# The end of the last group of a pre-norm block, tile by tile, with small unread products on TensorE

### What does this kernel compute?

```
# per sequence: x is 2048 x 512, f32; 16 heads of 32
h = layernorm(x)
q, k, v = split(h @ qkv_w + qkv_b)
local  = causal attention over a window of 128 keys
rq     = h @ rq_w + rq_b                       # 4 latent heads of 32
rk, rv = split(mean of h over chunks of 32 rows @ rkv_w + rkv_b)
remote = latent attention(rq, rk, rv) @ rout_w + rout_b
gate   = sigmoid(local @ gl_w + remote @ gr_w)  # one number for each head and row
mixed  = gate * local + (1 - gate) * remote
x2     = x + mixed @ out_w + out_b
n      = layernorm(x2)
out    = x2 + n @ int4(kernel) + bias + (n @ a) @ b
```

### Which lines change?

In the last group, tile 1's difference, gated sum and low part move from GpSimd to VectorE. The input rows of the last group for the residual are loaded early into `xin`, which is free by then, instead of late into `xres`, and get their bias early. For the last group VectorE normalises a tile as soon as its statistics are there, ScalarE makes the high f16 copy and VectorE the low part. TensorE turns and multiplies tile 0 and then tile 1, where it turned both and then multiplied both; LAST_RING follows. In four places `keep_warm` adds 20, 14, 12 and 12 products of 128x128 whose result nobody reads. New semaphores, which are left out below, carry the moved steps.

```diff
@@ -71,7 +71,7 @@
     ("gate", 0, -1), ("gate", 1, -1), ("yt", 1, -2), ("rep", 0, -1), ("rep", 1, -1), ("ffn", 0, -2), ("ffn", 1, -2),
     ("lt", 0, 0), ("lo", 0, 0), ("out", 0, -1), ("out", 1, -1), ("rem", 0, 0), ("rem", 1, 0), ("gate", 0, 0),
     ("rep", 0, 0), ("gate", 1, 0), ("yt", 0, -1), ("rep", 1, 0), ("ffn", 0, -1), ("out", 0, 0), ("yt", 1, -1),
-    ("out", 1, 0), ("ffn", 1, -1), ("yt", 0, 0), ("yt", 1, 0), ("ffn", 0, 0), ("ffn", 1, 0)]
+    ("out", 1, 0), ("ffn", 1, -1), ("yt", 0, 0), ("ffn", 0, 0), ("yt", 1, 0), ("ffn", 1, 0)]
 X_BY_PE = 2
 Y_BY_PE = 3
 BANKS = 4
...
@@ -500,7 +502,9 @@
 
             def last(g):
 
-                load_residual(g), load_residual(g + 1), store(g, 0), store(g, 1)
+                after(sp, xlo, GT_TILES * NG)
+                sp.dma_start(xin[:], x_dram[g]).then_inc(last_rows_in, 16)
+                load_residual(g), store(g, 0), store(g, 1)
                 for n in (1, 2):
                     store(g + n, 0), store(g + n, 1)
 
@@ -510,6 +514,11 @@
 
         @block.tensor
         def _(pe):
+
+            def keep_warm(dst, count):
+
+                for _ in range(count):
+                    pe.matmul(dst, ident16[:], ident16[:], start=True, stop=True)
 
             def turn_a():
 
@@ -762,7 +771,10 @@
                     if g == 1:
                         for n in range(PARTS["out"]):
                             pe.wait_ge(low_done["out", n], 1)
-                    after(pe, m_lo, GT_TILES * (g - 1) + j + 1)
+                    if (g, j) == (NG, 1):
+                        pe.wait_ge(last_m_lo, 1)
+                    else:
+                        after(pe, m_lo, GT_TILES * (g - 1) + j + 1)
                     ring_free(pe, g, "out", j)
                     mm = three(ring_bank(g, "out", j)[:], lambda s, k: mT[:, s, k, j * P:j * P + P],
                                lambda s, k: wout[:, s, k, :], KC)
@@ -850,9 +862,15 @@
                 scores(*at(6)), attend(*at(2)), turn(*at(4)), attend(*at(3)), latent_turn(g), attend(*at(4))
                 turn(*at(5)), latent_out(g), scores(*at(7)), project(g, 0), project(g, 1), turn(*at(6))
                 remote(g + 1, 0), remote(g + 1, 1), attend(*at(5)), attend(*at(6)), gates(g + 1, 0), turn(*at(7))
-                attend(*at(7)), gate_rows(g + 1, 0), gates(g + 1, 1), turn_y(g + 1, 0), gate_rows(g + 1, 1)
-                ffn(g + 1, 0), project(g + 1, 0), turn_y(g + 1, 1), project(g + 1, 1), ffn(g + 1, 1), turn_y(g + 2, 0)
-                turn_y(g + 2, 1), ffn(g + 2, 0), ffn(g + 2, 1)
+                keep_warm(ps_prev[:, 0:P], 20)
+                attend(*at(7)), gate_rows(g + 1, 0), gates(g + 1, 1), turn_y(g + 1, 0)
+                keep_warm(ps_prev[:, 0:P], 14)
+                gate_rows(g + 1, 1), ffn(g + 1, 0), project(g + 1, 0), turn_y(g + 1, 1), project(g + 1, 1), ffn(g + 1, 1)
+                turn_y(g + 2, 0)
+                keep_warm(ps_prev[:, 0:P], 12)
+                ffn(g + 2, 0), turn_y(g + 2, 1)
+                keep_warm(ps_prev[:, 0:P], 12)
+                ffn(g + 2, 1)
 
             run(body, last)
 
@@ -917,6 +935,12 @@
                     act.activation(yT[:, :, :, j * P:j * P + P], ring_bank(g, "yt", j)[:].bitcast(F16).rearrange(
                         "p (a k t) -> p a k t", a=2, k=KC), ACT.Copy).then_inc(ytr_out, 1)
 
+            def high_y_last(j):
+
+                act.wait_ge(xn2, GT_TILES * (NG - 1) + j + 1)
+                act.wait_ge(ytr, y_turns(NG - 2) + j + 1)
+                act.activation(ys[:, j, 0, :], x2n[:, j, :], ACT.Copy).then_inc(yhi, 1)
+
             def qk(g, n):
 
                 if is_group(g + 1):
@@ -996,7 +1020,10 @@
 
                 if is_group(g - 1):
                     t = slice(j * P, j * P + P)
-                    after(act, mix_done, GT_TILES * (g - 1) + j + 1)
+                    if (g, j) == (NG, 1):
+                        act.wait_ge(last_mix, 1)
+                    else:
+                        after(act, mix_done, GT_TILES * (g - 1) + j + 1)
                     after(act, out_mm, GT_TILES * (g - 2) + j + 1)
                     act.activation(mT[:, 0, :, t], msum[:, :, t], ACT.Copy).then_inc(m_hi, 1)
 
@@ -1095,8 +1122,8 @@
                 latent_exps(g, 1), take_prev(*at(5)), exps(*at(4)), exps(*at(5)), take_prev(*at(6)), mixed(g, 0)
                 local(g, g % 2, 0), mixed(g, 1), latent_turned(g), exps(*at(6)), take_prev(*at(7)), exps(*at(7))
                 remote(g + 1, 0), remote(g + 1, 1), gates(g + 1, 0), local(g, g % 2, 1), gates(g + 1, 1)
-                y_evicted(g + 1, 0), mixed(g + 1, 0), mixed(g + 1, 1), y_evicted(g + 1, 1), y_evicted(g + 2, 0)
-                y_evicted(g + 2, 1)
+                y_evicted(g + 1, 0), mixed(g + 1, 0), mixed(g + 1, 1), y_evicted(g + 1, 1), high_y_last(0)
+                y_evicted(g + 2, 0), high_y_last(1), y_evicted(g + 2, 1)
 
             run(body, last)
 
@@ -1149,6 +1176,11 @@
                         pool.wait_ge(rows_in, 16 * N_ROWS)
                     after(pool, xres_loaded, 16 * g)
                     pool.tensor_tensor(xres[:, j, :], xres[:, j, :], o_bias[:], ALU.add).then_inc(xres_b, 1)
+
+            def bias_last_rows(j):
+
+                pool.wait_ge(last_rows_in, 16)
+                pool.tensor_tensor(xin[:, j, :], xin[:, j, :], o_bias[:], ALU.add).then_inc(last_rows_b, 1)
 
             def split_qk(g, n):
 
@@ -1277,12 +1309,12 @@
                 bias_residual(g, 0), bias_residual(g, 1), normalise(*at(-1)), split_y(g, 0), rstd_y(g - 2, 1)
                 bias_y(g, 0), bias_y(g, 1), normalise(*at(0)), split_y(g, 1), mix(g, 0), normalise(*at(1)), mix(g, 1)
                 normalise(*at(2)), normalise(*at(3)), add_gated(g, 0), add_gated(g, 1), normalise(*at(4))
-                norm_latent(g), normalise(*at(5)), split_mix(g, 0), split_mix(g, 1), normalise(*at(6))
-                bias_y(g + 1, 0), rstd_y(g - 1, 0), bias_y(g + 1, 1), normalise(*at(7)), rstd_y(g - 1, 1)
-                mix(g + 1, 0), split_y(g + 1, 0), add_gated(g + 1, 0), mix(g + 1, 1), split_mix(g + 1, 0)
-                add_gated(g + 1, 1), split_y(g + 1, 1), split_mix(g + 1, 1), bias_residual(g + 1, 0)
-                bias_residual(g + 1, 1), bias_y(g + 2, 0), rstd_y(g, 0), rstd_y(g, 1), split_y(g + 2, 0)
-                split_y(g + 2, 1), bias_y(g + 2, 1)
+                norm_latent(g), normalise(*at(5)), split_mix(g, 0), split_mix(g, 1), bias_last_rows(0), bias_last_rows(1)
+                normalise(*at(6)), bias_y(g + 1, 0), rstd_y(g - 1, 0), bias_y(g + 1, 1), normalise(*at(7))
+                rstd_y(g - 1, 1), mix(g + 1, 0), split_y(g + 1, 0), add_gated(g + 1, 0), split_mix(g + 1, 0)
+                split_y(g + 1, 1), rstd_y(g, 0), rstd_y(g, 1)
+                pool.wait_ge(ylo, GT_TILES * NG)
+                bias_y(g + 2, 0), bias_y(g + 2, 1)
 
             run(body, last)
 
@@ -1579,9 +1611,45 @@
                     t = slice(j * P, j * P + P)
                     n = GT_TILES * (g - 1) + j + 1
                     after(dve, rep_mm, n)
-                    after(dve, dif_done, n)
+                    if (g, j) == (NG, 1):
+                        dve.wait_ge(last_dif, 1)
+                    else:
+                        after(dve, dif_done, n)
                     dve.scalar_tensor_tensor(msum[:, :, t], ring_bank(g, "rep", j)[:].rearrange("p (c t) -> p c t", c=NC),
                                              0.5, msum[:, :, t], ALU.add, ALU.mult).then_inc(gd_done, 1)
+
+            second = slice(P, 2 * P)
+
+            def mix_last():
+
+                dve.wait_ge(loc_out, GT_TILES * NG)
+                dve.wait_ge(rem_out, 2 * NG)
+                dve.wait_ge(m_lo, GT_TILES * (NG - 1))
+                dve.tensor_tensor(msum[:, :, second], loc[:, (NG - 1) % 2, :, second], rem[:, :, second],
+                                  ALU.subtract).then_inc(last_dif, 1)
+
+            def add_gated_last():
+
+                dve.wait_ge(gd_done, GT_TILES * NG)
+                dve.tensor_tensor(msum[:, :, second], msum[:, :, second], rem[:, :, second], ALU.add).then_inc(last_mix, 1)
+
+            def split_mix_last():
+
+                dve.wait_ge(m_hi, GT_TILES * NG)
+                dve.tensor_tensor(mT[:, 1, :, second], msum[:, :, second], mT[:, 0, :, second],
+                                  ALU.subtract).then_inc(last_m_lo, 1)
+
+            def norm_y_last(j):
+
+                dve.wait_ge(rstd2, GT_TILES * (NG - 1) + j + 1)
+                dve.wait_ge(ylo, GT_TILES * (NG - 2) + j + 1)
+                dve.tensor_scalar(x2n[:, j, :], x2[:, j, :], meanvar[:, 1, j, 0:1], rstd[:, 1, j:j + 1], ALU.subtract,
+                                  ALU.mult).then_inc(xn2, 1)
+
+            def split_y_last(j):
+
+                dve.wait_ge(yhi, GT_TILES * (NG - 1) + j + 1)
+                dve.tensor_tensor(ys[:, j, 1, :], x2n[:, j, :], ys[:, j, 0, :], ALU.subtract).then_inc(ylo, 1)
 
             def residual(g, j):
 
@@ -1592,9 +1660,13 @@
```

(17 more changed lines are left out.)

### What did one profiled run look like?

One profiled execution on the slowest core, in us unless ns is written; L12 is line 12 of the kernel. 1 busy time (PEld: TensorE's weight loads), 2 busy tenths in 40 slices (PEclk: granted clock), 3 DMA queues, 4 the chain that ended last, 5 costly groups with the idle time before them and its releaser, 6 DMA issues.

```text
span 445.8 us, 11729 instructions; the slowest of 8 cores (440.2 to 445.8 us)
## 1 busy us (share of the span) xinstructions
PE 396.4 (89%) x4234; PEld 279.7 (63%) x4234; DVE 388.1 (87%) x834; ACT 282.4 (63%) x992; POOL 291.5 (65%) x282
## 2 busy tenths in 40 slices
PE   0475989579989999999999999999999999799785
PEld 0363578347865886588658865787578655655432
DVE  5898869999899999899989998999898969979652
ACT  1544758967886588458845884588548863986311
POOL 3983104655787788578857885778567746856872
PEclk9997678968999999999999999999999999989799
DMA  7988301333025322642258224622342331000201
GB/s 193 291 122 227 103 4 29 79 84 97 13 61 119 120 54 50 148 131 48 50 143 143 44 56 115 160 42 67 97 118 49 73 96 72 2 2 2 94 26 71
DMA packets 45897, 38.95 MB, mean 87 GB/s; under 512 B 29888, under 2 KB 30912, under 8 KB 45840
## 3 DMA queue, kind: packets, MB, share of 16 engines
q1 hardware_dynamic: 43872, 38.03, 34.2%
q0 software_dynamic: 416, 0.17, 0.2%
q10 hardware_dynamic: 1552, 0.01, 0.2%
HBM read 15.64 MB, written 4.19 MB: 44 GB/s over the span
## 4 chain that ended last, share of the span: by engine, by line
PE 76%; DVE 11%; ACT 6%; issue 3%; DMA 2%; POOL 1%; SPq 0%; DVEq 0%; ACTq 0%
PE wide L542 50%; PE ps_pt L573 6%; PE ps_loc L588 6%; PE ps_own L564 3%; PE ps_prev L556 3%; PE wide L744 2%; DMA stage<-L_attn_qkv_w 2%; PE wide L668 1%; DVE prob_t L1481 1%; ACT lat_s L954 1%; DVE prob L1464 1%; DVE qk_max L1301 1%; ACT qk_f L927 1%; ACT prob L899 1%; DVE gate_s L1573 1%
## 5 line engine op out<-in xcount | busy, mean ns | idle before, releaser
L1225 POOL TENSOR_TENSOR prob<-prob,pinv 128x512 f32<-128x512 f32 x64 | 66.8, 1044 | 77.7 <-DVE pinv L1473 77.7
L899 ACT ACTIVATE prob<-prob,ebias 128x128 f32<-128x128 f32 x256 | 99.6, 390 | 2.1
L542 PE MATMUL wide<-xT,wqk 128*128 128x256 f16 x768 | 94.6, 283 | 4.3 <-DVE wqk L397 4.3
L542 PEld LDWEIGHTS wide<-xT,wqk 128*128 128x128 f16 x768 | 77.3, 102 | 15.8 <-DVE wqk L397 4.4
L890 ACT ACTIVATE prob<-ps_prev 128x512 f32<-128x512 f32 x60 | 35.5, 592 | 60.4 <-PE ps_prev L559 60.4
L1157 POOL TENSOR_TENSOR qk_s<-qk_f,qk_s 128x512 f16<-128x512 f32 x32 | 38.3, 1195 | 31.4 <-DVE qk_s L1555 31.4
L1480 DVE TENSOR_TENSOR prob_t<-ps_pt,prev_t 128x512 f32<-128x512 f32 x64 | 43.0, 672 | 17.1 <-PE ps_pt L573 16.7
L1464 DVE COPY_PREDICATED prob<-own_mask,ps_own 128x512 f32<-128x512 int32 x64 | 46.6, 728 | 1.6 <-ACT prob L888 1.5
L899 ACT ACTIVATION_READ_ACCUMULATOR prob<-prob,ebias 128x1 f32 x256 | 47.8, 187 | 0.0
L542 PE MATMUL wide<-wffn,yT 128*128 128x512 f16 x192 | 47.0, 398 | 0.0
L542 PE MATMUL wide<-wv,xT 128*128 128x512 f16 x192 | 46.6, 394 | 0.0
(11 more groups left out here) (238 smaller groups left out, 845.0 us busy)
## 6 DMA issues: line engine op xcount, KB each, us to landing
q_st<-qk_s SPq DMA_DIRECT2D x96, 64.0 KB, 2.0
k_st<-qk_s SPq DMA_DIRECT2D x96, 64.0 KB, 2.0
xin<-L_attn_x SPq DMA_DIRECT2D x8, 512.0 KB, 4.3
stage<-L_attn_x SPq DMA_DIRECT2D x8, 512.0 KB, 4.8
y<-stage SPq DMA_DIRECT2D x16, 256.0 KB, 2.1
stage<-L_attn_qkv_w SPq DMA_DIRECT2D x4, 512.0 KB, 9.0
vals<-L_attn_qkv_w SPq DMA_DIRECT2D x1, 1024.0 KB, 17.3
prob_t<-L_attn_rkv_w SPq DMA_DIRECT2D x1, 512.0 KB, 12.2
```

The costliest lines, as they stand in the source:

```text
L542: mm = pe.matmul(outp, lhs(a, k), rhs(b, k), start=(t == 0), stop=(t == len(terms) - 1))
L899: ins = act.activation(prob[:, slot(g, s), h, :], prob[:, slot(g, s), h, :], ACT.Exp, scale=r_exp, bias=ebias[:, s % 2, h:h + 1], accum_ou ...
L1225: pool.tensor_tensor(prob[:, slot(g, s)], prob[:, slot(g, s)], pinv[:, s % 2].unsqueeze(2).to_broadcast([P, HQ, P]), ALU.mult).then_inc(no ...
```

### What were the times without the change?

| | |
|---|---|
| median of 3 runs | 448.43 us (448.0 to 448.63) |
| profiled execution, its own time | 447.61 us |
| its span, slowest core (core 6) | 445.8 us |
| spans of the eight cores | 440.2 to 445.8 us |
| mean granted TensorE clock, core 6 / others | 0.953 / 0.960 to 0.969 |
| TensorE matmuls busy | 396.4 us (89%) |
| VectorE busy | 388.1 us (87%) |
| GpSimd busy | 291.5 us (65%) |
| ScalarE busy | 282.4 us (63%) |
| chain that ended last, share on TensorE | 76% |

### What was predicted before the run?

The prediction took TensorE's chain in each core's last 35 us, at a lowered clock, as the bound. 1.4 us there plus 0.7 at the end made 2.1 off 448.43: 446.3 us, range 444.8 to 447.9.

### Did it help?

Run time stayed within half a per cent, down by 0.49%.

The changed kernel takes 445.59 us, the median of 6 runs (445.02 to 446.59); the kernel before took 448.03 us beside it (446.44 to 448.63). The ratio is 0.9951 with a 95% interval of 0.9931 to 0.9972, which is 2.2 us less (448.03 x 0.0049). The profiled execution took 446.0 us.

The account below looks back on a forecast made before the run.

Parts of the forecast that it names:

- 1.8 for the product and 0.5 for the work ahead of it: Last 35 us: with the clock held, the first ffn product gives back 1.8 us, gate, transpose and spreading products some 0.5.
- they would hold the clock: Added small products in TensorE's idle gaps just ahead of the slow ffn product keep the clock, at 0.54 before, from falling.
- a VectorE delay of 0.9 us: VectorE forming tile 1's difference must wait for the local result's copy, so the second gate_s lands about 0.9 us later.
- 1.4 us net for the first half: Clock gains of 1.8 and some 0.5 us, less the later second gate_s of about 0.9 us: 1.4 us earlier.
- the tile-by-tile order of TensorE as the source of the gain at the end: Last two ffn products: going tile by tile starts the first about 2.4 us sooner, of which only 0.7 us is kept.
- 2.4 for an earlier first product: First of the last ffn products starts about 2.4 us sooner: subtraction leaves GpSimd, tile 0 skips waiting for the other's statistics.
- some 1.6 for turning and eviction between the two: Between the last two ffn products, 0.6 us of turning and 1.02 us of eviction of tile 1 stand bare.
- no hindrance: At the end of the kernel, stores and the biased residual rows end early enough; no time was assigned to them.
- The way to a slower time: Clock falls anyway, small products delay attention and spreading products about 1 us each, plus 0.9 us and bare eviction: 449.8 us.

### Why was the prediction right in its time and wrong in three of its steps?

The forecast was 446.3 us, 2.1 us less; measured were 445.59 us and a ratio of 0.9951, 2.2 us less. Times below are counted on each core from the start of the copy of the last local result out of PSUM. By that count the changed kernel ends after 26.9 us on every core; the kernel before ended after 29.2 to 29.4 on six cores and after 30.4 and 31.0 on two.

**The main cause is TensorE's clock.** Before, it fell on all eight cores from full speed to about 0.5, the 1.2 GHz level, around that copy (on core 2 some three microseconds later), after TensorE had waited 1.4 us for the transposed probabilities, and stayed there for up to seven microseconds. The first ffn product took 4.2 to 4.8 us and not 2.75, and the first residual sum (VectorE's sum of tile 0's out product and its input rows) came after 11.0 us or a little more on seven cores. In the changed kernel the clock stays at the higher level on every core and the sum comes after 8.94 us. With the small products taken out of the changed kernel the clock fell on five of eight cores; one where it fell had its sum at 11.01 us and its end at 29.03, one where it held 8.94 and 26.92. The same program thus shows the price, 2.1 us, with nothing else moved. The prediction had put it at 2.3 us, 1.8 for the product and 0.5 for the work ahead of it. The Trainium skill, "TensorE: Matmul & The Clock Gate", section "What's actually happening", says that "the default state is throttled, and activity releases the throttle"; the traces agree in that 34 unread products, put into the kernel before and nothing else, held at 1.00 the clock that was 0.50 there without them.

**What the small products do.** That they would hold the clock was assumed, and it held: the 20 and 14 alone, put into the kernel before, gave a first ffn product of 2.75 us on all eight cores. In the two profiled executions without them the clock fell on 13 of 16 cores, eight of eight before and five of eight with the regrouping alone; in the six with them on none of 48. Whether eight against five is the regrouping or chance, one profiled execution of each does not settle, and TensorE's gap of 1.38 us ahead of the fall is the same in both. The last 24 small products brought nothing: without them all cores ended after the same 26.9 us. What the first 34 are worth in the kernel's own time is not shown: without any small product three of four comparable executions took 443.6 to 445.5 us and one 448.1, which suggests that the clock often held there by itself.

**A step that failed: a VectorE delay of 0.9 us.** The prediction had VectorE's new difference, which waits for the copy, push the second gate_s (the gate of tile 1 in f16, which TensorE waits for) back by 0.9 us, and so took 1.4 us net for the first half. gate_s ended 0.3 us earlier instead (3.04 against 3.32), and 2.1 us were gained. The wait is there: with tile 1's mixing back on GpSimd gate_s started 0.6 us sooner. But it then lasted 1.17 us, until a sum on GpSimd had ended, where it takes 0.28 us in the changed kernel, in which it starts ahead of that sum. The prediction took the 0.73 us of before for the work of that instruction; most of it was waiting. On the eight cores of before it started anywhere from 2.15 to 2.70 us after the copy's start and yet ended at 3.32 or 3.33 on all of them, on core 6 0.15 us behind GpSimd's sum (419.97 against 419.82). The Trainium skill, "SBUF — State Buffer", section "Who interferes with whom", has it that a VectorE instruction with two SBUF inputs contends with a GpSimd instruction that reads SBUF, and that the order of issue decides which of the two blocks. The traces agree: where GpSimd's sum had started first, gate_s ended 0.14 and 0.15 us behind it, and where gate_s had started first, it took 0.28 us.

**A step that failed: the tile-by-tile order of TensorE as the source of the gain at the end.** Forecast were 0.7 us there, from 2.4 for an earlier first product less some 1.6 for turning and eviction between the two; the stretch from the first residual sum to the last ffn sum became 0.5 us shorter, 14.96 to 14.45. Both terms came out near: counted from the first residual sum the first product starts 2.3 us sooner, and 1.6 us lie between the two products. The prediction left out that the pair runs in 5.34 us when it is not parted and in two times 2.76 when it is. Nor is the order what brings the gain. With both tiles turned first and multiplied afterwards, all else as changed but for 12 of the small products, the last sum started at 23.34 us on all cores against 23.39. The tile-by-tile order lets the first product begin early but leaves turning and eviction bare between the two, and the two cancel. What shortens the end is what feeds it, taken together: the normalisation of tile 0 ahead of tile 1's statistics, the high parts on ScalarE and the low parts on VectorE; no run parts these three. With only small products and early residual rows added to the kernel before, the one core where the clock held took 14.96 us for the stretch as before, and with tile 1's mixing back on GpSimd it still took 14.44, so neither the rows nor the mixing bring it. GpSimd's low part and VectorE's normalisation no longer collide; that normalisation took 1.44 us before beside GpSimd's 1.15 us, and 0.55 us now.

**A step that was missing: the clock at the end.** The prediction took the second half as if it always ran at the full clock. With only the 20 and 14 small products added to the kernel before, GpSimd's late bias sums held the first residual sum until 10.36 us. With the residual rows also loaded early, which the prediction named only as no hindrance, it came at 9.0 us, but on five of six cores (two more were granted a clock of 0.81) the clock then fell ahead of the last pair of products, and they ended at 28.6 to 28.9 us, against 27.17 on the core where it held. That kernel had a ratio of 0.9978 (0.9942 to 1.0014) to the one before, not told apart from no change. So of 2.1 us gained in the first half some 1.5 were given back, and the regrouped end is what keeps them: where the clock falls in the first half, the whole regrouping is worth 0.2 us, and where it holds there, 1.7 to 2.0 on most cores (28.6 to 28.9 less 26.9). At the regrouped end the clock fell to 0.50 on no core of the five profiled kernels that have it. That its shorter gaps are the reason (1.1 us twice without the last small products, 1.6 and 1.4 in the order before) is argued and not shown: with both last tiles turned first, a single gap of 1.7 us did not make it fall either.

**Why the sum still came out.** The first half gave 0.7 us more than forecast, the end 0.2 less, and 0.3 us came back behind the start of the last sum, where the span ends 3.5 us after it and not 3.2. The clock was the right main term; that the total met the forecast so closely is in part luck, since a delay that did not come and a loss that nobody forecast nearly cancel. The way to a slower time, 449.8 us, did not come up; the terms it names, about 1 us twice, 0.9 and the bare eviction, don't add up to the 1.4 us that it lies above 448.43.

### What carries over to other kernels?

Where a chain leaves TensorE waiting, compare equal products in the timeline: 4.5 us beside 2.75 for the same shape is the clock, and here it was worth 2.1 us on a core where it fell, more than any reordering. Holding the clock in one gap pays only if the next gap holds it too, so follow it to the end of the chain before the gain is booked. And before work is moved onto an engine, look whether the duration read for its neighbours is work or a wait for another engine, since the move can change both.

### What did the runs show of the hardware that was not expected?

- The same program and the same gaps keep the clock on one core and lose it on another of one execution (8.94 and 11.01 us to the first residual sum without the small products). The same idle gaps of 1.4 to 1.6 us thus cost nothing or 1.4 to 2.1 us. The two at the end of the order before had the clock fall on two of eight cores in the kernel before, on all eight with the small products alone, and on five of six with the rows early too.
- Small products are cheap while they fit a gap: 20 of 128x128 took 1.28 us, from 415.08 on, in a wait for VectorE that lasted until 416.62 in any case.
- The span ends 3.5 us after the start of the last sum in the four profiled kernels with tile 1's mixing on VectorE, and 3.2 us after it in the four without, the one before among them. In the former one packet on an instruction queue (0.01 MB) moves on every core, 0.3 to 1 us behind the last instruction; in the latter none does on any core. Whether fetching instructions is the 0.3 us was not tried.
